# Flamingo gated cross-attention block, first batch: scores issued ahead of the key chunks, fourth queries, keys and values spread over the steps, down weights' load and the last scales later

## The diff under test

Before the steps, PE issues the second pair of score tiles ahead of the fourth query chunk, and the first two key chunks of the second half of the batches no longer stand there: keys of the second half go to steps 1 (two chunks), 3 and 5. ScalarE copies the fourth queries inside step 0, and the copies and splits of the second keys follow them; the store of all keys goes from step 5 to step 7, and the load of the down weights from step 6 to step 8. Values go to other steps, splits of the weights up to two steps earlier or later. On VectorE the low output weights and their scale go from step 15 to 18, the scales of the down weights from 15 to 17. SyncE loads batch 1's keys and mask after the steps instead of in them.

```diff
-V_STEP = [0, 1, 3, 4, 6, 8, 9, 11]
+V_STEP = [0, 2, 4, 6, 8, 9, 10, 11]
+KEY_STEPS = {1: (0, 1), 3: (2,), 5: (3,)}
-ACROSS_STEPS = {1: WV, 6: WG, 10: WU, 11: WO, 15: WD}
-SPLIT_STEPS = {1: [(WG, 0)], 3: [(WG, 1)], 4: [(WG, 2)], 5: [(WG, 3)], 7: [(WU, 0)], 8: [(WU, 1)], 9: [(WU, 2)],
-               10: [(WU, 3)], 12: [(WO, 0)], 13: [(WD, 0)], 15: [(WD, 1)]}
-CLEAR_STEPS = {3: [(1, 0)], 4: [(1, 1)], 17: [(2, 0)], 18: [(2, 1)]}
-LOW_STEPS = {6: WG, 11: WU, 15: WO}
+ACROSS_STEPS = {1: WV, 6: WG, 10: WU, 12: WO, 15: WD}
+SPLIT_STEPS = {0: [(WG, 0)], 2: [(WG, 1)], 3: [(WG, 2)], 4: [(WG, 3)], 8: [(WU, 0), (WU, 1)], 9: [(WU, 2)],
+               10: [(WU, 3)], 13: [(WO, 0)], 15: [(WD, 0)], 16: [(WD, 1)]}
+CLEAR_STEPS = {6: [(1, 0)], 7: [(1, 1)], 17: [(2, 0)], 18: [(2, 1)]}
+LOW_STEPS = {6: WG, 11: WU, 18: WO}
@@ SyncE
-                    if n == 14:
-                        sp.wait_ge(k_stored, 16)
-                        load_keys(1)
-                        load_mask(1)
                 sp.wait_ge(w_hi_done, HI_ORDER.index(WO) + 1)
                 sp.wait_ge(w_lo_done, HI_ORDER.index(WO) + 1)
                 sp.dma_start(x1[:, :, :], x_v[0]).then_inc(first_res_loaded, 16)
+                sp.wait_ge(k_stored, 16)
+                load_keys(1)
+                load_mask(1)
                 turn_layernorm(0, 1)
@@ ScalarE
                     if n == 0:
-                        copy_keys(0, 1)
-                        copy_keys(1, 1)
-                        high_keys(0)
-                    if n == 1:
-                        copy_keys(2, 1)
-                        copy_keys(3, 1)
-                    if n == 2:
-                        high_keys(1)
-                    if n == 5:
+                        copy_q(0, 3)
+                    for c in KEY_STEPS.get(n, ()):
+                        copy_keys(c, 1)
+                    if n in (1, 6):
+                        high_keys(n // 6)
+                    if n == 7:
                         act.wait_ge(k_lo_done, 2)
                         act.dma_start(k_all, k_parts).then_inc(k_stored, 16)
-                    if n == 6:
+                    if n == 8:
                         act.wait_ge(w_hi_done, 2)
                         act.wait_ge(w_lo_done, 2)
                         act.dma_start(stage_a[:, :].rearrange("p (m n) -> p m n", m=MH),
...
             copy_q(0, 2)
-            copy_q(0, 3)
@@ VectorE
-                    if n in (2, 4):
-                        low_keys(n // 2 - 1)
+                    if n in (2, 7):
+                        low_keys(n // 7)
-                    if n == 11:
+                    if n == 12:
                         weight_scales(WO)
-                    if n == 15:
+                    if n == 17:
                         integer_scales(WD)
                         output_scales()
@@ TensorE
                 elif n > KD:
                     pe.wait_ge(q_copied, c)
+                    if n == KD + 1:
+                        pe.wait_ge(gmax_done, GROUP_OF[WV] + 1)
-                if g == 2:
+                if g == 3:
                     pe.wait_ge(k_copied, KD + 2)
-                    if n == 0:
-                        keys(2, 1)
-                        keys(3, 1)
+                    for c in KEY_STEPS.get(n, ()):
+                        keys(c, 1)
             query_chunk(0, 2)
+            scores(0, 0, 1)
             query_chunk(0, 3)
-            scores(0, 0, 1)
             values(0, 0)
             values(0, 1)
-            keys(0, 1)
-            keys(1, 1)
             first_batch()
```

More of the change, by code:

```diff
@@ L1187, in projection_scale @@
                                   ALU.mult).then_inc(bound_done, 1)
-                dve.wait_ge(bound_done, 4)
+                dve.wait_ge(bound_done, 7)
                 dve.scalar_tensor_tensor(proj_scale[:, 1:2], proj_scale[:, 0:1], W_TOP ** -2, tgate[:, 0:1],
                                          ALU.mult, ALU.mult).then_inc(bound_done, 1)
-                dve.wait_ge(bound_done, 5)
+                dve.wait_ge(bound_done, 8)
             def hidden_scales():
@@ L1206, in output_scales @@
                                   ALU.mult).then_inc(bound_done, 1)
-                dve.wait_ge(bound_done, 6)
+                dve.wait_ge(bound_done, 4)
                 dve.tensor_tensor(out_pow[:, 1:2], out_pow[:, 0:1], pow_w[:, 2:3],
                                   ALU.mult).then_inc(bound_done, 1)
-                dve.wait_ge(bound_done, 7)
+                dve.wait_ge(bound_done, 5)
                 dve.scalar_tensor_tensor(out_scale[:, :], out_pow[:, 1:2], DEQUANT / (H_TOP * W_TOP), tgate[:, 1:2],
@@ L1213, in output_scales @@
                 dve.tensor_reduce(big_w[:, 0:1], gmax[:, WG:WD + 1], AX.X, ALU.max).then_inc(bound_done, 1)
-                dve.wait_ge(bound_done, 8)
+                dve.wait_ge(bound_done, 6)
                 dve.tensor_scalar(flags[:, 3:4], big_w[:, 0:1], EXACT, None, ALU.is_gt).then_inc(flag_done, 1)
```

## The program it belongs to

```python
def block(x, ctx, mask, g_xattn, g_ffn, ...):
    q = split_heads(layernorm(x) @ Wq + bq)          # 16 heads of 32
    k, v = split_heads(ctx @ Wk + bk), split_heads(ctx @ Wv + bv)
    scores = einsum('bhqd,bhkd->bhqk', q, k) / sqrt(32)
    probs = softmax(where(mask == 0, -1e9, scores))
    x = x + tanh(g_xattn) * (merge(probs @ v) @ Wo + bo)
    y = layernorm(x)
    h = silu(y @ (w_gate / 127).T) * (y @ (w_up / 127).T)   # integer weights, hidden 1536
    return x + tanh(g_ffn) * (h @ (w_down / 127).T)
```

## The kernel as it stood

| what | value |
|---|---|
| median of 3 runs | 847.58 us |
| profiled execution, its time and its span | 849.1 us, 847.3 us |
| PE / DVE / ACT / POOL busy in the span | 93% / 70% / 60% / 39% |
| PE busy from 60 to 130 us | 31.38 of 70 us |
| PE busy from 130 to 190 us | 59.24 of 60 us |
| down weights, 3072 KB, issue to landing | 16.2 us |
| keys of all batches to HBM, 1232 KB, issue to landing | 6.3 us |

### One profiled run, no edit

One profiled execution on the slowest core, in us unless ns is written; L12 is line 12 of the kernel. 1 busy time (PEld: TensorE's weight loads), 2 busy tenths in 40 slices (PEclk: granted clock), 3 DMA queues, 4 the chain that ended last, 5 costly groups with the idle time before them and its releaser, 6 DMA issues. The chain is left out here.

```text
span 847.3 us, 14449 instructions
## 1 busy us (share of the span) xinstructions
PE 784.8 (93%) x4252; PEld 349.7 (41%) x4252; DVE 590.7 (70%) x1179; ACT 507.4 (60%) x1547; POOL 327.7 (39%) x363
## 2 busy tenths in 40 slices
PE   4896419999999999999999999999999999999998
PEld 3442104444444444444444444444444444434443
DVE  6868786677568777685877686876767687845441
ACT  2587754796179814994289617981599339941330
POOL 2244264344325432443434442453244333452330
PEclk9998658999999999999999999999999999999999
DMA  7939777245743475246634564447424662443001
GB/s 258 339 118 281 151 114 144 81 87 103 163 110 74 90 167 141 50 83 142 134 82 80 104 160 109 78 85 186 123 50 88 144 140 77 88 100 80 8 0 50
DMA packets 235862, 98.73 MB, mean 117 GB/s; under 512 B 212808, under 2 KB 218552, under 8 KB 235704
## 3 DMA queue, kind: packets, MB, share of 16 engines
q1 hardware_dynamic: 232408, 90.81, 47.2%
q10 hardware_dynamic: 3424, 7.55, 2.9%
HBM read 36.46 MB, written 11.54 MB: 57 GB/s over the span
## 5 line engine op out<-in xcount | busy, mean ns | idle before, releaser
L596 POOL TENSOR_TENSOR stage_a<-stage_b,stage_a 128x512 f16<-128x512 f32 x96 | 111.1, 1157 | 288.2 <-ACT stage_a L754 288.2
L714 ACT ACTIVATE prob<-prob,nmax 128x77 f32<-128x77 f32 x512 | 176.1, 349 | 11.9 <-DVE nmax L1109 6.2
L1367 PE MATMUL big<-xt,wg_hi 128*128 128x512 f16 x768 | 182.0, 380 | 0.5 <-DMA xt<-xn 0.5
L1367 PE MATMUL big<-xt,wu_hi 128*128 128x512 f16 x768 | 181.6, 380 | 0.0
L1575 PE MATMUL big<-wd_hi,stage_a 128*128 128x512 f16 x768 | 169.8, 380 | 0.3 <-POOL stage_a L596 0.3
L1136 DVE SCALAR_TENSOR_TENSOR stage_b<-stage_b,big 128x512 f32<-128x512 f32 x96 | 65.7, 685 | 94.0 <-ACT stage_b L747 91.5
L584 POOL TENSOR_TENSOR prob<-prob,rsums 128x308 f32<-128x308 f32 x128 | 96.8, 774 | 57.1 <-DVE rsums L1114 57.1
L1367 PEld LDWEIGHTS big<-xt,wu_hi 128*128 128x128 f16 x768 | 73.9, 98 | 93.4 <-issue 6.0
L1575 PEld LDWEIGHTS big<-wd_hi,stage_a 128*128 128x128 f16 x768 | 73.5, 98 | 94.3 <-issue 5.5
L1367 PEld LDWEIGHTS big<-xt,wg_hi 128*128 128x128 f16 x768 | 70.5, 98 | 85.3 <-issue 0.7
L724 ACT ACTIVATE p<-prob 128x616 f16<-128x616 f32 x128 | 90.7, 714 | 24.1 <-POOL prob L584 17.4
(11 more groups left out here) (143 smaller groups left out, 959.7 us busy)
## 6 DMA issues: line engine op xcount, KB each, us to landing
xa<-in_x SPq DMA_DIRECT2D x9, 1024.0 KB, 5.2
out<-x SPq DMA_DIRECT2D x28, 256.0 KB, 2.2
stage_a<-in_wg_t SPq DMA_DIRECT2D x1, 3072.0 KB, 13.7
stage_b<-in_wu_t SPq DMA_DIRECT2D x1, 3072.0 KB, 20.8
stage_a<-in_wd_t ACTq DMA_DIRECT2D x1, 3072.0 KB, 16.2
x<-in_x SPq DMA_DIRECT2D x12, 256.0 KB, 2.9
x<-in_x ACTq DMA_DIRECT2D x12, 256.0 KB, 2.6
wd_lo<-in_ctx_t SPq DMA_DIRECT2D x2, 616.0 KB, 9.1
```

Of the source, the lines that this page charges most:

```text
L596: pool.tensor_tensor(h_lo[:, m, :], hf[:, m % 2, :], h_hi[:, m, :], ALU.subtract).then_inc(h_lo_done, 1)
L714: ins = act.activation(cols, cols, ACT.Exp, bias=nmax[:, c % 2, t, j:j + 1], accum_out=psums[:, c % 2, t, j:j + 1])
L1367: mm = pe.matmul(bank, lhs, rhs, start=(n == 0), stop=(n == len(pairs) - 1))
```

## Measured

New time over old: 1.0022, so close to no change.

The changed kernel takes 851.58 us (median of 20 runs) against 849.36 us for the kernel before in the same sessions: a ratio of 1.0022, 95% interval 1.0013 to 1.0031. It is about 2 us slower, where 5 us of gain were forecast, and 851.58 us lies outside the predicted range.

A forecast was written before the change was run, and what follows sets the result against it. TensorE was taken as busy throughout from about 130 us, with a chain through ScalarE, VectorE and the transposes before that. Terms 3 - 3 + 2 + 4 - 1 = 5 us gained gave 842.6 us, range 838.0 to 848.5.

The forecast's parts named there:

- the first batch passes into the total nearly one to one: TensorE is busy without a break from about 130 us, so the first batch's earlier gain or loss reaches the total.
- Head: Before and in the first steps: maximum of the value weights about 7 us earlier, about 3 us of it kept.
- Middle: 3 us charged for the key store: Middle steps: the last splits of the up weights now wait for the 6.3 us key store; 3 us lost.
- counter-case: ScalarE stalls in steps 7 and 8, late down-weights load holds last transposes, lead lost: about 851 us; chance of slower 0.14.
- Middle: 2 us won where VectorE waited for the last values: VectorE's 3.58 us wait for the last value product shrinks, no longer behind the output weights' maximum; 2 us gained.
- End: 4 us gained: Low output weights (2.79 us) and key loads (2.65 us) leave the path to the last transposes, TensorE's 8.27 us wait.
- The residual's load and the layernorm's transposes, 1 us charged: After the steps: residual loaded later, layernorm transposes stand behind the key loads; 1 us lost.

## Review

### Why the prediction was wrong

The main cause of the slowdown is the flag on which TensorE branches before the first projection. The change moved its computation on VectorE from step 15 to step 17, behind the third chunk's low attention, which waits for ScalarE, and the flag was written at 121.84 us instead of 119.43. TensorE started its next product 5 us behind the flag in both kernels, nearly 4 us of it in the branch itself, so its start slid from 124.65 to 126.94 us. This move alone, made in the kernel before, cost 0.18% (0.03% to 0.32%); taken back in the changed kernel it gave about 0.3% (ratio 0.9993 instead of 1.0022). It made the total slower than before only because a second part of the change had used up the lead of the first steps: the keys of the second half of the batches, split and stored later, stopped ScalarE twice. Splitting them one step earlier turned 1.0022 (1.0013 to 1.0031) into 0.9990 (0.9974 to 1.0006).

Point by point:

- **That the first batch passes into the total nearly one to one.** Right: the first gate product started 1.50 us later, the span grew by 1.3 us.
- **Head: VectorE's 6.82 us wait for the maximum of the value weights falls away, 3 us of it kept.** Right in mechanism: the wait fell to 1.07 us. The lead in step 6 was 6.5 us, twice the 3 us forecast. The 32 matmul records of 8.46 us in front of that maximum are four key chunks of eight records each, where the prediction speaks of eight groups; the sum does not depend on it.
- **Middle: 3 us charged for the key store.** Right place, wrong size. ScalarE waited 4.57 us for the low keys and 3.60 us for the store, VectorE 6.15 us in turn, and of 6.52 us of lead 0.25 us was left by step 10, a loss of 6.3 us for the 3 us charged. The first of the two waits was named only in the counter-case, not in the sum. With the split a step earlier step 9 began 3.9 us sooner and the projection 5.2 us sooner.
- **Middle: 2 us won where VectorE waited for the last values.** The wait shrank from 3.58 to 0.43 us, but the lead did not grow. ScalarE met a new wait of 9.29 us for a value store, queued behind a transpose that itself waits for the up weights' low part. At the third chunk's weighing, the last product on TensorE ahead of the flag, the changed kernel was 0.37 us ahead (114.97 against 115.34 us): head and middle together gave that, not 2 us. What this new wait cost by itself was not tried.
- **End: 4 us gained, because low output weights and key loads leave the path to the last transposes.** This is the step that failed. Those two did leave it: the second transpose, the later of the two that TensorE's next product needs, landed at 119.39 us instead of 124.56. But TensorE gained nothing. A row of the trace before named a DMA as releaser of its 8.27 us idle time, and the prediction took that for the whole cause without asking what else the program does there: it waits for a flag, reads it and branches. In the kernel before that branch ended at 124.33 us, so earlier transposes alone could win 0.23 us; in the changed kernel it ended at 126.78. From the third chunk's weighing, 0.37 us ahead, to the start of the projection, 2.37 us behind, the stage gave -2.7 us instead of +4. The low output weights were in the way of the flag as well: with the scales back in step 15 and the low part still in step 18, the flag was written at 115.80 us, 3.6 us earlier than in the kernel before; the low part's own pass there took 2.79 us of it.
- **The residual's load and the layernorm's transposes, 1 us charged.** Neither held TensorE up in the changed kernel. The real cost of the late loads was the mask. VectorE waits for it between two halves of the projection's operand, 2.0 us in the changed kernel, unseen by TensorE while the flag is late, and 4.5 us with the flag early (1.6 us with the keys split a step earlier). With the flag early, a mask loaded in step 14 again took the ratio from 0.9993 to 0.9960; with the flag late, the same move left it at 1.0015.
- **The counter-case, about 851 us, by stalls at the key store and transposes held up by the late load of the down weights.** The number came close to 851.58 us and its first half was right. Its second half was not: ScalarE's wait for the transposes, 3.53 us before, vanished, and that load landed in 12.4 us instead of 16.2. The late flag, which made the loss, stood in neither case, so that the number came close is partly luck.

So most of the reordering was worth having, if less than the 5 us forecast. With flag and mask where they were before, the rest of the change makes the kernel 0.4% faster (0.25% to 0.56%), 3.4 us; the two moves together took that away and 0.2% besides.

The 5 us between the flag and TensorE's next product, 4.95 to 5.41 us in the seven profiles with the branch, went away when the wait, the read and the branch were removed: the product then started 0.15 us behind its last operand. In the seven profiles the read of the flag took about 0.5 us and the compare-and-branch 3.86 to 4.18 us, and within each of these branches one block of 16 KB came over the queue for instructions; without the branch none came there. The Trainium skill ("Runtime: NRT & Kernel Launch", "Instruction fetch mechanics") says that a taken branch whose target is outside the instruction window makes the engine fetch the target by DMA before it goes on; the traces agree with that. The Trainium skill ("Advanced Engine Details and Errata", "Control Flow Timing") puts a compare-and-branch at about 108 ns. The branches that close TensorE's loops took 0.08 to 0.24 us in the kernel before and in the changed one, but this one took 3.86 us in both, and the measurement decides.

One thing stays open. In each of the seven profiles a transpose was issued 0.36 to 0.45 us before the branch began, and it landed 0.14 to 0.23 us after the branch ended, 4.4 to 4.8 us after its issue; without the branch the transpose issued at the same place landed after 3.05 us. No run tells whether the fetch held the transpose or the transpose the fetch, nor how long the branch takes with no transpose under way.

### What to carry to other kernels

When a late stage is said to wait for a transfer, list every wait and every control-flow step that the program has there, flags and branches among them, and measure from the end of each producer to the start of the consumer: a distance that stays the same in two kernels points to the true chain. A releaser that the profile names is only the last; here the branch had ended only 0.23 us before the transfer that was named. Compute the operand of a branch as early as its inputs allow, for about 5 us passed behind it in every kernel here that had the branch. Moving work "off the path" in an in-order queue moves it in front of something else, so after each such move look for the next wait on that engine, here a mask and a store, before counting the gain.

### What the runs showed of the hardware that was not expected

- About 5 us passed on TensorE between the write of a flag and the first product behind the branch on it, in seven profiles: 0.5 us for the read of the flag, 3.86 to 4.18 us for the branch, with one 16 KB block of instructions fetched in it. The fetch itself is recorded at 1.13 us in the changed kernel.
- A pause of 2 us in a busy stretch was followed by a granted clock of 0.50, that is 1.2 GHz, from 134 to 136 us, in the changed kernel with the scales and the flag back in step 15, after 1.00 from 130 to 132 us. Behind the pause eight products in a row began 0.43 us apart instead of 0.22, an estimated 1.7 us on top of the pause. A pause of 1.21 us at the same place, in the kernel without the branch, was followed by a granted clock of 1.00.
- A later start of the projection was partly given back: it began 2.37 us later in the changed kernel and the first gate product only 1.50 us later. In both kernels the granted clock rose from 0.50 at nearly the same time, about 132 us, so that less of the projection ran at the lower level.
